# A graph network's attention and weight passes: the third bf16 part computed on VectorE in place of GpSimd

**Profiler page.** How to read it: one execution, slowest core, us unless ns; L and a number is a source line. 1 busy time by engine, 2 the same in 40 slices (tenths; PEclk the granted TensorE clock), 3 DMA queues, 4 the chain that set the end, 5 groups by cost and what they waited for, 6 DMA issues and landing times.

```text
span 7446.0 us, 249151 instructions
## 1 busy us (share of the span) xinstructions
PE 5436.3 (73%) x89629; PEld 3680.3 (49%) x89629; DVE 6220.0 (84%) x14551; ACT 3601.3 (48%) x8819; POOL 1552.1 (21%) x2084
## 2 busy tenths in 40 slices
PE   3888888888477777747774566554888886888887
PEld 1222222222266666646664555443666665666665
DVE  8999999999899999988888888888667666676666
ACT  3555555555133333334443333333666665666665
POOL 2333332332233333310002333332000000000000
PEclk6555555555587777778887776887999999999999
DMA  1000000000133344300002222221222222222222
GB/s 35 1 1 1 1 1 1 1 1 1 51 134 135 132 135 135 135 27 0 0 0 63 69 68 69 69 69 54 75 73 74 75 72 65 78 76 73 73 75 64
DMA packets 262867, 420.78 MB, mean 57 GB/s; under 512 B 72215, under 2 KB 73751, under 8 KB 262791
## 3 DMA queue, kind: packets, MB, share of 16 engines
q1 hardware_dynamic: 261446, 419.09, 18.1%
q0 software_dynamic: 576, 0.52, 0.0%
q10 hardware_dynamic: 768, 0.16, 0.0%
HBM read 408.40 MB, written 11.28 MB: 56 GB/s over the span
## 4 chain that ended last, share of the span: by engine, by line
issue 59%; DVE 25%; POOL 9%; PE 4%; DVEq 2%; ACT 1%; DMA 1%; POOLq 0%; ACTq 0%; SPq 0%
POOL arena L559 8%; DVE arena L1447 7%; DVE arena L1468 6%; DVE arena L1463 3%; DVE arena L1747 3%; PE PS L919 1%; PE PS L1106 1%; DVEq L1446 1%; PE PS L1091 1%; PE PS L920 1%; DVE arena L1934 0%; DVE arena L1944 0%; DVE agg L1939 0%; DMA rows_h<-Hn 0%; ACT arena L686 0%
## 5 line engine op out<-in xcount | busy, mean ns | idle before, releaser
L1747 DVE TENSOR_TENSOR arena<-iotab,arena 128x1024 bf16<-128x1024 bf16 (+3 forms) x1764 | 1538.9, 893 | 269.3 <-PE PS L1171 243.2
L816 ACT ACTIVATE arena<-PS 128x384 bf16<-128x384 f32 x2450 | 1075.0, 488 | 630.8 <-PE PS L1164 558.3
L1051 PE MATMUL PS<-arena 128*128 128x204 bf16 (+1 forms) x4900 | 709.1, 305 | 738.1 <-POOL arena L559 736.2
L686 ACT ACTIVATE arena<-PS,m 128x196 bf16<-128x196 f32 x1813 | 767.0, 423 | 898.6 <-PE PS L920 480.8
L559 POOL TENSOR_TENSOR arena<-arena 128x544 bf16<-128x544 f32 (+3 forms) x588 | 754.9, 1284 | 1596.4 <-ACT arena L738 1596.0
L1164 PE MATMUL PS<-Hp,arena 128*128 128x192 bf16 (+1 forms) x4900 | 732.5, 251 | 394.4 <-ACT arena L816 308.5
L1033 PE MATMUL PS<-Hp,arena 128*128 128x72 bf16 (+1 forms) x14700 | 904.6, 216 | 133.4 <-DVE arena L1764 42.2
L1171 PE MATMUL PS<-arena 32*128 32x192 bf16 x41552 | 965.2, 242 | 44.8 <-DVEq L2023 43.5
L1764 DVE TENSOR_SCALAR arena<-arena,pidx 128x1024 bf16<-128x1024 bf16 (+3 forms) x1176 | 844.2, 718 | 114.7 <-PE PS L1164 85.6
L1051 PEld LDWEIGHTS PS<-arena 128*128 128x128 bf16 x4900 | 505.8, 117 | 822.1 <-issue 533.0
L1171 PEld LDWEIGHTS PS<-arena 32*128 32x128 bf16 x41552 | 832.5, 93 | 124.2 <-DVEq L2023 64.7
(11 more groups left out here) (339 smaller groups left out, 7841.6 us busy)
## 6 DMA issues: line engine op xcount, KB each, us to landing
arena<-codes SPq DMA_DIRECT2D x735, 256.0 KB, 3.2
arena<-codes SPq DMA_DIRECT2D x245, 512.0 KB, 3.7
arena<-codes SPq DMA_DIRECT2D x147, 320.0 KB, 3.3
arena<-codes SPq DMA_DIRECT2D x49, 640.0 KB, 3.9
rows_h<-Hn SPq DMA_DIRECT2D x4, 1568.0 KB, 8.8
rows_l<-Y SPq DMA_DIRECT2D x1, 1764.0 KB, 10.0
arena<-in_dst SPq DMA_DIRECT2D x2, 806.0 KB, 6.3
out_x<-X SPq DMA_DIRECT2D x1, 1536.0 KB
```

The costliest lines, as they stand in the source:

```text
L686: act.activation(junk[:, j % 4, :], ps[j % 4][:, 0:KEYS], ACT.Relu, bias=m256[:, 0:1], accum_out=rank[:, j:j + 1]).then_inc(k_rank, 1)
L816: act.activation(RG[g % 2][:, 2 * i:2 * i + 2, :].rearrange("p k c -> p (k c)"), ps[q % 2][:, 0:2 * RW], ACT.Copy).then_inc(r_ev, 1)
L1051: last = pe.matmul(to, OD[g % 3][:, k, :], W3[g % 2][:, k, 0:used], start=(g % 3 == 0 and k == 0), stop=(g == 2 and k == GS[g] - 1))
L1747: return dve.tensor_tensor(to.rearrange("p k (n t) -> p k n t", t=4), iotab1[:, 0:n].rearrange("p (n t) -> p n t", t=4)[:, None, :, :] .to ...
```

**Timings so far.**

| what | value |
|---|---|
| time, median of 3 runs | 7449.1 us (7448.96 to 7452.48) |
| time of the profiled execution | 7447.73 us |
| its span | 7446.0 us |
| VectorE busy, whole span | 6220.0 us (84%) |
| TensorE busy, whole span | 5436.3 us (73%) |
| ScalarE busy, whole span | 3601.3 us (48%) |
| GpSimd busy, whole span | 1552.1 us (21%) |
| GpSimd's last subtraction (L559), both passes | 588 times, mean 1284 ns |
| VectorE's subtraction (L1816), both passes | 588 times, median 710 ns |
| ScalarE's roundings (L733, L738) | 588 times each, mean 662 ns |
| stretch 2000 to 2600 us (attention): busy of VectorE, TensorE, ScalarE, GpSimd | 553.81, 433.64, 211.65, 201.79 us |
| stretch 4200 to 4800 us (weight): the same | 523.41, 359.69, 195.86, 186.65 us |
| granted clock in these two stretches | 0.79 and 0.74 |

**Computes.**

```python
# layer 0 (attention): h is layer-normed and passed through ReLU
h = (x @ W).reshape(n, HEADS, CH)
e = leaky_relu(a_src[src] + a_dst[dst], 0.2)
e = exp(e - segment_max(e, dst)[dst])
alpha = e / (segment_sum(e, dst)[dst] + 1e-16)
out = segment_sum(h[src] * alpha[:, :, None], dst)
# layer 1: degrees and sums of the neighbours; layer 3: eight relations, two convolutions
# layer 2 (weight):
msgs = x[edge_src] * edge_weight[:, None]
agg = segment_sum(msgs, edge_dst)
out = agg @ W.T + b
```

**Patch.**

`lowest`, the last subtraction of the split, is issued by VectorE, in `body` directly behind the one-hots of the next group, with the same operands and semaphores. GpSimd's program in the two passes keeps only the work on the few edges. The order of the other instructions of each engine is the same.

```diff
-            def lowest(order, dx, g, v):          # GpSimd
-                n = dx * NG + g
-                sz = GS[g]
-                pool.wait_ge(f_mid, order * NN + n + 1)
-                pool.tensor_tensor(W3[g % 2][:, 0:sz, 2 * v:3 * v], Rf[g % 2][:, 0:sz, 0:v],
-                                   W3[g % 2][:, 0:sz, v:2 * v], ALU.subtract).then_inc(f_low, 1)
...
-                for g in range(NG):
-                    lowest(0, 0, g, WV)
...
-                with pool.Fori(1, WINDOWS) as d:
-                    for g in range(NG):
-                        lowest(0, d, g, WV)
+                pool.wait_ge(f_mg, 16 * 2 * MC)
+                mlink(pool.tensor_tensor(Dm, Dm, Gm[:, :, DIM:WIDE], ALU.add))
...
-                with pool.Fori(1, WINDOWS) as d:
-                    for g in range(NG):
-                        lowest(1, d, g, DIM)
...
+                def lowest(dx, g):                # VectorE
+                    sz = GS[g]
+                    dve.wait_ge(f_mid, dx * NG + (order * NN + g + 1))
+                    dve.tensor_tensor(W3[g % 2][:, 0:sz, 2 * v:3 * v], Rf[g % 2][:, 0:sz, 0:v],
+                                      W3[g % 2][:, 0:sz, v:2 * v], ALU.subtract).then_inc(f_low, 1)
...
                             one_hots(dx + 1, 0)
+                        lowest(dx, g)
                         if g == 2 and not first:
                             evict(dx - 1, 1)
```

More of the change, by code:

```diff
@@ L573, in _ @@
                 gather_few(Dm, td, 1)
-                for g in range(NG):
-                    lowest(0, 0, g, WV)
[L576 to L586, removed]
-                with pool.Fori(1, WINDOWS) as d:
-                    for g in range(NG):
-                        lowest(0, d, g, WV)
+                pool.wait_ge(f_mg, 16 * 2 * MC)
+                mlink(pool.tensor_tensor(Dm, Dm, Gm[:, :, DIM:WIDE], ALU.add))
+                pool.sem_inc(f_mmx, 1)
+                pool.wait_ge(f_mexp, 1)
+                for h in range(HEADS):
+                    mlink(pool.tensor_tensor(
+                        Wm[:, :, h * CH:(h + 1) * CH], Gm[:, :, h * CH:(h + 1) * CH],
+                        Wm[:, :, DIM + h:DIM + h + 1].to_broadcast((P, MC, CH)), ALU.mult))
+                split_few(Wm, Gm[:, :, 0:WV], W3m, WV, 0, WV, 2 * WV)
             pool.wait_ge(s_table, 16 * 3)
@@ L608, in _ @@
                 gather_few(Gm[:, :, 0:DIM], th[2], 0)
-                for g in range(NG):
[L610 to L615, removed]
-                with pool.Fori(1, WINDOWS) as d:
-                    for g in range(NG):
-                        lowest(1, d, g, DIM)
+                pool.wait_ge(f_mg, 16 * 4 * MC)
+                mlink(pool.tensor_tensor(Wm[:, :, 0:DIM], Gm[:, :, 0:DIM], few_bc(mw[:, 0, :], DIM), ALU.mult))
+                mlink(pool.tensor_copy(W3m[:, :, 3 * DIM:3 * DIM + 8], mtyp8[:, :, :]))
+                split_few(Wm[:, :, 0:DIM], Gm[:, :, 0:DIM], W3m, DIM, 0, DIM, 2 * DIM)
             for n in (3, 4):
```

**Outcome.** The kernel now needs 2.4% more time.

The changed kernel took 7631.5 us against 7449.1 us: 1.0245 times as long, 95% interval 1.023 to 1.026. One of its four executions, 7832.0 us, was in a slower state, and the ratio is of the fast ones alone. The forecast was 7640 us (7560 to 7710).

What follows compares the result with a forecast made beforehand. VectorE was taken to set the pace in both passes. A net loss of about 60 us in the attention pass and about 130 us in the weight pass made 190 us, so 7640 us, range 7560 to 7710 us.

Steps and rivals of the forecast that it cites:

- That VectorE sets the pace in both passes: Both passes: VectorE is busy for 554 of 600 us in the attention stretch and 523 of 600 in the weight stretch.
- That GpSimd's subtraction was off the critical path: Both passes: GpSimd only runs this subtraction, off the critical path; the change adds 294 a pass to VectorE's critical path.
- That GpSimd's subtraction slowed some of VectorE's work, and which: Attention pass, given back per window: about 1.0 us each for few edges' one-hots and sums, 0.8 for turned one-hots.
- The attention pass's gross cost: Attention pass: the added subtractions, about 0.64 us from start to start, lengthen a window of six groups by about 4.0 us.
- That the weight pass gets less back: Weight pass, per window: turned one-hots give back only about 0.5 us, VectorE then waiting for ScalarE; few edges 0.9, sums 0.5.
- The wait for the second rounding: Weight pass: the subtraction waits for ScalarE's second rounding, hidden only in part by the one-hots, an estimated 0.2 us a group.
- The sum of the weight pass: Weight pass: the net loss after what is given back, written as 2.7 us a window, about 130 us.
- The strongest way to a faster time: Both passes: removing GpSimd's operation gives back over 4 us a window, kernel near 7400 us; chance of faster 0.06.

**Why the prediction was right, and where its terms missed.**

The main cause: the passes run at VectorE's pace, and the change puts 588 subtractions of about 0.7 us on it. With the subtraction taken from every engine the kernel takes 7220.7 us; on GpSimd it costs 228 us more, on VectorE behind the one-hots 411 us. The difference is the measured loss of 182 us. A good part of the 411 us is not the subtraction but its place: the same subtractions on VectorE, put behind the next group's multiplication, cost 176 us, and the kernel with them takes 7397.2 us, 52 us (0.7%) less than with GpSimd.

- **That VectorE sets the pace in both passes** was right: the added subtractions show as longer passes, 43 us in the attention pass and 139 us in the weight pass. With the change in the attention pass alone the kernel took 7493.0 us, 44 more than before, and the weight pass kept its length. VectorE is not alone in it: in the weight pass VectorE waited 65 us for ScalarE's first rounding before the change and 124 after it.
- **That GpSimd's subtraction was off the critical path** was right, though the page before puts 8% of its chain on it. VectorE waited for it nowhere; TensorE did, 736 us in both passes. That wait did not set the time: with the subtraction on VectorE behind the next group's multiplication TensorE waited longer for the third part, 840 us, and the kernel was faster. What GpSimd's subtraction cost, it cost by making VectorE's operations longer.
- **That GpSimd's subtraction slowed some of VectorE's work, and which** was right. With the subtraction left out, the attention pass fell by 134 us and the weight pass by 92; the forecast had put these at 2.8 and 1.9 us a window, 137 and 93 us in 49 windows. In the attention pass the turned one-hots gave back 1.1 us a window and not the 0.8 that was foreseen, and the three groups together became 155 us shorter, of which 134 reached the pass; that the foreseen sum still came so close is in part luck. The few edges' one-hots went from a mean of 567 to 246 ns and the additions into the sums from 793 to 229. GpSimd's operation alone does it: run beside the changed kernel on tiles that nobody else needs, it brought the turned one-hots from 743 back to 969 ns and cost 249 us. The Trainium skill, page "SBUF — State Buffer", section "SBUF: two separate sides", tells of a port pair that VectorE and GpSimd share as an exclusive lock: a GpSimd operation, or one of VectorE in a two-port mode or with two SBUF inputs, holds it for its whole length if it starts first, and the other waits. The trace agrees: in that run VectorE's own subtraction of two SBUF tiles took 925 instead of 724 ns in the mean, 1.74 us where GpSimd's operation had started before it, and the multiplication that reads PSUM 414 against 416.
- **The attention pass's gross cost** was sized too high: 4.0 us a window, 196 us, where the pass with VectorE's subtraction is 177 us longer than the pass with none. Part of the difference is a wait that the subtraction fills: ahead of the 256-wide multiplication VectorE idled 19.8 us without the subtraction, 7.8 of them for ScalarE's exponentials, and 7.4 us with it, none for ScalarE. So the pass lost 43 us, not 60.
- **That the weight pass gets less back** was right in its mechanism. Its turned one-hots became 94 us shorter in sum with the subtraction left out, and the wait for ScalarE's first rounding behind them grew from 36.5 to 95.9 us: VectorE arrives earlier and waits.
- **The wait for the second rounding**, estimated at 0.2 us a group, was right: in a typical group VectorE's subtraction starts 0.79 us after the one-hots ahead of it, where an operation that waits for nobody starts after 0.60. With its wait and work, VectorE's subtraction made the weight pass 231 us longer than with none; the forecast's terms (3.7 and six times 0.2 us a window) make 240.
- **The sum of the weight pass** was added wrongly: the stated terms, 3.7 + 1.2 less 0.5, 0.9 and 0.5, make 3.0 us a window, 147 us, and not the 2.7 and 130 that were written. Measured were 2.84 us a window, 139 us in 49 windows. The attention pass's term 17 us too high and this one 9 too low partly cancelled, and it is in part luck that 7640 came within 9 us of the measured time; with the terms added properly the forecast would have been near 7656 us, still in the range.
- **The strongest way to a faster time**, that GpSimd slows most of VectorE's work and gives back over 4 us a window, did not happen: it was 2.7 us in the attention pass and 1.9 in the weight pass, and the multiplications that read PSUM were not slowed (417 ns in the attention pass beside GpSimd's subtraction, 418 without it).

**What to carry to other kernels.**

Price an operation that leaves an idle engine by two sums: what it cost the busy engine where it was (look for operations whose shortest execution is far below their mean, and for what ran beside those) and what it costs where it goes, with the waits at the new place. Between two engines that hand work back and forth, the place matters as much as the engine: an instruction that would wait for its input right behind its producer can fill another wait one step later, which here was worth 234 us with the same work on the same engine. Shortening an operation that hides a wait gives back only what sticks out beyond the wait, and a wait is longer than its idle column where records overlap: measure from start to start.

**What the runs showed of the hardware beyond what was expected.**

The two engines hold each other up: a GpSimd subtraction that started 0.05 us behind VectorE's took 1.66 us, where the shortest of its size had taken 1.16; and a VectorE subtraction that started 0.39 us behind GpSimd's took 1.74 us, where its mean without GpSimd was 0.72.

TensorE's mean granted clock was lower the longer the weight pass took. The weight pass before, after the change, with no subtraction, and with the subtraction behind the next multiplication (span, stretch us, then busy us of PE, PEld, DVE, ACT and POOL with their counts, PEclk, DMA share, GB/s):

```profile
3974.90:5134.60 1159.70, 680.44 (x9895) 607.72 (x9892) 1013.25 (x2241) 379.69 (x586) 364.50 (x299) 0.77 0.23 68
```

```profile
4019.20:5318.20 1299.00, 760.70 (x9896) 663.87 (x9894) 1065.20 (x2535) 379.79 (x586) 3.13 (x6) 0.66 0.21 61
```

```profile
3835.70:4903.90 1068.20, 636.99 (x9881) 561.42 (x9879) 861.58 (x2241) 379.81 (x586) 3.47 (x6) 0.81 0.25 74
```

```profile
3978.70:5081.20 1102.50, 639.30 (x9890) 587.70 (x9887) 1020.40 (x2534) 379.84 (x586) 3.56 (x6) 0.80 0.23 72
```

The mean granted clock, a mixture of the levels 1.2 and 2.4 GHz, fell from 0.77 to 0.66 with the change and rose to 0.81 without the subtraction, for the same number of matrix products. TensorE was 80 us longer busy at 0.66, but none of VectorE's idle time in that pass is put down to TensorE (2.8 us in the kernel before): in this trace no wait shows a cost of the lower clock.
